# Rounding the second FFN weight behind the combination of group 0's delay weights instead of ahead of the choice of delays

### What is the reference?

```python
# attention: q from layernorm(x), k and v from ctx, 16 heads of 16
qf, kf = rfft(q, axis=1), rfft(k, axis=1)
corr = irfft(qf * conj(kf), n=512, axis=1).mean(axis=-1)
weights, delays = top_k(corr, 6)              # six delays for each sequence and head
w = softmax(weights)
out = sum_k w[k] * v[(t - delays[k]) % 512]   # a circular convolution of v with g
x = x + out @ Wo.T + bo
# feed-forward, with h = layernorm(x)
wq = clip(round(w * scale), -1, 1) / scale    # scale = 1 / mean(|w|); for w1 and w2
x = x + bitlinear(gelu(bitlinear(h, w1, b1)), w2, b2)
```

### Which lines change?

DVE's list keeps all its instructions. The two passes that round w2 (`quantise_weights(1)`) move from ahead of `choose(0)` to behind `combine_g(0)`. The rounding of w1 stays where it was.

```diff
             mean_weights()
             scale_weights()
             quantise_weights(0)
-            quantise_weights(1)
             choose(0)
             multiply(2, (0,))
             dve.wait_ge(s["late_in"], LATE)
             weigh(0)
             multiply(2, (1,))
             dve.tensor_copy(eye16[:], eye[:]).then_inc(s["consts"], 1)
             combine_g(0)
+            quantise_weights(1)
             part_b1()
             copy_g_spectrum(0)
             multiply(3)
```

### What did one profiled run look like?

How to read it: one execution, slowest core, us unless ns; L and a number is a source line. 1 busy time by engine, 2 the same in 40 slices (tenths; PEclk the granted TensorE clock), 3 DMA queues, 4 the chain that set the end, 5 groups by cost and what they waited for, 6 DMA issues and landing times.

```text
span 153.7 us, 2502 instructions
## 1 busy us (share of the span) xinstructions
PE 140.6 (91%) x742; PEld 97.7 (64%) x742; DVE 123.2 (80%) x316; ACT 94.1 (61%) x188; POOL 85.1 (55%) x152
## 2 busy tenths in 40 slices
PE   6789799999999759999999999899999699999881
PEld 2444698549745459675857987558666357566771
DVE  1769997999999994027479699998999989798971
ACT  3024758768430402321121793999999999999990
POOL 3045059969412660079956045695982555847771
PEclk9999999999999965999999999999999999999999
DMA  4999999605920069100000007704593998998943
GB/s 157 302 359 358 380 348 371 178 0 73 169 30 0 4 90 169 17 2 0 2 0 6 0 0 132 107 0 72 103 136 70 170 202 153 169 199 193 203 119 106
DMA packets 30321, 19.80 MB, mean 129 GB/s; under 512 B 17122, under 2 KB 29283, under 8 KB 30308
## 3 DMA queue, kind: packets, MB, share of 16 engines
q1 hardware_dynamic: 26084, 15.45, 37.8%
q0 software_dynamic: 4224, 4.19, 18.9%
HBM read 9.40 MB, written 2.10 MB: 75 GB/s over the span
## 4 chain that ended last, share of the span: by engine, by line
PE 28%; ACT 15%; issue 8%; DVE 5%; POOL 4%; DMA 3%; SPq 2%; POOLq 0%; ACTq 0%; DVEq 0%
PE psum L590 7%; PE psum L487 5%; PE psum L431 4%; ACT x_f L840 3%; ACT prod L840 3%; ACT wf L831 3%; DMA kv_f<-kv_f 3%; PE psum L603 2%; PE psum L500 2%; ACT xq L821 2%; PE psum L523 2%; PE psum L621 2%; POOL hr L1433 1%; PE psum L514 1%; POOL hm L1442 1%
## 5 line engine op out<-in xcount | busy, mean ns | idle before, releaser
L487 PE MATMUL psum<-wkv,c_f 128*128 128x512 f32 x56 | 25.4, 594 | 0.0
L1212 DVE TENSOR_REDUCE hmax<-wf 128x1 f32<-128x1025 f32 x16 | 19.4, 1217 | 1.9 <-ACT wf L831 1.9
L742 ACT COPY kv_f<-psum 128x512 f32<-128x512 f32 x16 | 9.2, 583 | 17.9 <-PE psum L487 14.8
L649 PE MATMUL psum<-w2q,kv_f 128*128 128x256 f16 x128 | 16.5, 273 | 2.6 <-DMA kv_f<-kv_f 1.7
L831 ACT ACTIVATE wf<-psum,xdeq 128x1024 f32<-128x1024 f32 x16 | 17.6, 1122 | 0.2 <-PE psum L623 0.2
L621 PE MATMUL psum<-w1q,xq_t 128*128 128x512 f16 x64 | 16.4, 379 | 0.8 <-issue 0.8
L487 PEld LDWEIGHTS psum<-wkv,c_f 128*128 128x128 f32 x56 | 10.3, 190 | 10.2 <-issue 10.0
L649 PEld LDWEIGHTS psum<-w2q,kv_f 128*128 128x128 f16 x128 | 11.9, 98 | 6.8 <-DMA kv_f<-kv_f 2.2
L500 PE MATMUL psum<-wq,x_f 128*128 128x256 f32 x64 | 15.1, 381 | 0.0
L603 PE MATMUL psum<-wo,out_t 128*128 128x256 f32 x64 | 14.8, 382 | 0.0
L590 PE MATMUL psum<-fold_signal,out_f 128*128 128x256 f32 x64 | 14.7, 381 | 0.0
(11 more groups left out here) (166 smaller groups left out, 316.9 us busy)
## 6 DMA issues: line engine op xcount, KB each, us to landing
ctx_in<-in_ctx SPq DMA_DIRECT2D x4, 512.0 KB, 7.3
res<-in_x SPq DMA_DIRECT2D x4, 512.0 KB, 6.8
res<-bo_all POOLq DMA_DIRECT2D x4, 512.0 KB, 6.9
res<-b_all POOLq DMA_DIRECT2D x4, 512.0 KB, 6.0
out<-res SPq DMA_DIRECT2D x16, 128.0 KB, 2.4
wf<-in_w_t SPq DMA_DIRECT2D x1, 1024.0 KB, 8.6
wf<-in_w_t SPq DMA_DIRECT2D x2, 512.0 KB, 10.7
wkv<-in_wkv_t SPq DMA_DIRECT2D x1, 512.0 KB, 6.6
```

The lines of the kernel that those rows point to most:

```text
L487: mm = pe.matmul(bank(K_BANKS + ft), c_f[:, c, ft * P:(ft + 1) * P], wkv[:, c, :], start=(c == 0), stop=(c == NC - 1))
L649: mm = pe.matmul(psum[:, Y_BANKS + t % 2, 0:D], hq_t[:, t % HQ, k, :], w2q[:, k, :], start=(k == 0), stop=(k == NK - 1))
L1212: dve.tensor_reduce(hmax[:, j:j + 1], hid_and_least[j], AX.X, ALU.max, apply_absolute_value=True).then_inc(s["hmax_made"], 1)
```

### How fast was the old version?

| what | value |
| --- | --- |
| time, median of 2 runs (lowest, highest) | 157.29 us (155.94, 158.63) |
| time of the profiled execution | 155.33 us |
| its span in the trace | 153.7 us |
| busy share of the span: PE, DVE, ACT, POOL | 91%, 80%, 61%, 55% |
| PE, correlations of group 0 (L514), start and length | 43.72 us, 1.91 us |
| PE, last spectrum of q for sequence 2 (L500), start and length | 50.83 us, 1.89 us |
| mean granted clock of PE | 0.978 |

### What was predicted before the run?

The prediction took DVE to set the pace around the change, with PE waiting once. The 2.73 us wait plus clock savings of 1.75, about 0.5 and about 0.9 us make about 6 us: from 157.29 to 151.0 us, between 148.8 and 153.8.

### Did it help?

New time over old: 0.975, so faster.

| | before | after |
| --- | --- | --- |
| median (lowest to highest, executions) | 155.84 us (152.5 to 158.63, 10) | 150.04 us (149.42 to 150.86, 11) |
| profiled execution, its span | 155.33 us, 153.7 us | 149.48 us, 147.9 us |
| mean granted clock of PE in it | 0.978 | 0.997 |

The kernel is faster: the ratio is 0.975, with a 95% interval of 0.9703 to 0.9798. That ratio counts undisturbed executions only, so it leaves out the longest ones of before and puts the gain at about 3.8 us; the medians of all executions are 5.80 us apart. The times after lie within 1.44 us of one another, those of before within 6.13 us.

The account below looks back on a forecast made before the run.

Parts of the forecast that it names:

- PE's wait: Ahead of turning g for group 0: PE's idle 2.73 us, waiting for the weights of g, goes.
- the clock behind it: PE's turn of g and 32 transforms: clock stays up, saving 1.75, about 0.5 and about 0.9 us.
- the weights ready at about 52.5 us: DVE's weights of g: done at about 52.5 us, as PE finishes the last spectrum of q.
- the two sets of 16 transforms: PE behind the turn of g: the sets, 3.78 and 2.56 us before, save 1.75 and about 0.5 us.
- The moved passes: DVE's rounding of w2, 2.24 plus 0.69 us, with gaps 2.97, fits into DVE's later idle time.
- the idle stretch: DVE's idle 6.95 us ahead of copying g's spectrum: some 3 us shorter, still with room for 2.97.
- The chain behind the turn: From the turn of g to the feed-forward block: waits run through PE, so the end moves by the same amount.

### Why was the prediction right?

The forecast was 151.0 us, between 148.8 and 153.8; measured were 150.04 us. The forecast gain was a sum of 5.88 us: 2.73 for PE's wait and 3.15 for the clock behind it. Taken from the profiled execution before, 155.33 us, that sum gives 149.45 us, and the profiled execution after took 149.48. The forecast itself is about 1 us high because it set out from 157.29 us, the median of two executions, where ten have 155.84; from 157.29 us the sum gives 151.4, not quite the 151.0 that was stated.

- **The main cause.** PE stood idle for 2.73 us, because the weights of g for group 0 came late from DVE, behind the rounding of w2, and PE's clock fell with that idle stretch. The change takes the wait away, and with it the fall. The kernel before with 12 idle-filling matmuls in that wait, and nothing else changed, took 152.65 us against 155.44 us beside it: 2.8 us are the clock. The 2.6 us from there to the 150.04 us after the change are the wait. Put back on PE alone, a wait of 2.70 us made the changed kernel take 154.72 us (152.18 to 155.57). The split into 2.8 and 2.6 us is rough, as the kernel before spread from 153.49 to 156.02 us in that comparison.
- **The wait goes.** The prediction had the weights ready at about 52.5 us, as PE ends the last spectrum of q; they were ready at 52.41 us, and PE's idle time ahead of the turn of g went from 2.73 us to nothing that the timeline shows.
- **The clock stays up.** Forecast were savings of 1.75 and 0.5 us on the two sets of 16 transforms and 0.9 us on the turn. Measured: 1.73 (3.78 to 2.05), 0.54 (2.56 to 2.02) and 0.84 us (1.91 to 1.07).
- **The moved passes cost nothing where they went.** They fit, and 1.74 us of DVE's idle time is left behind them. Here a term was mis-sized, without harm to the time: the prediction took them over at 2.97 us and had the idle stretch shrink by some 3 us, which would have left about 1 us. They took 2.0 us (55.96 to 57.96), because the first pass no longer overlaps an addition of 1.25 us on POOL: 1.28 us instead of 2.24. With that addition moved away in the kernel before, the pass took 1.29 us there too. The Trainium skill, page "SBUF — State Buffer", section "Who interferes with whom", says that DVE in certain fast modes and GpSimd lock each other out of a port pair for a whole instruction. The trace agrees in kind: POOL's addition had begun 0.10 us ahead of the pass and overlapped it by 1.15 us, and the pass took 0.95 us longer; that the ports were the cause is not shown.
- **All of it reaches the end.** The chain behind the turn runs through PE, as forecast, but for DVE's choice for group 1: the product behind the 32 transforms started 5.89 us earlier, the turn of g for group 1 5.88 us (84.41 to 78.53), and the span is 5.8 us shorter.
- **What the prediction did not see.** It took the time before for one number with one profile. The time is a mixture: in seven further executions of the kernel before it went with the mean clock, 155.34 to 156.02 us at 0.978 and 153.49 and 154.19 us at 0.989 and 0.987. Four of the first ten took 156.31 to 158.63 us; what made these longer still is not shown. The gain over a single execution of before therefore lies between about 2.5 us (152.5 us, the shortest) and 8.6 us (158.63 us, the longest). The sum of 5.88 us holds for the profiled case, in which the clock was at 0.50 from about 55.3 to 62 us.

### What carries over to other kernels?

Work without a near deadline (here the rounding of a weight first needed in the feed-forward block) does not belong ahead of a short chain on which PE waits; look for a stretch in which its engine idles for someone else and put it there. Where a stretch behind a wait of PE runs at the lower clock, count the wait twice: once as idle time, once as the slow matmuls behind it. If the wait cannot be removed, cheap matmuls into a free bank recover the second part, here 2.8 of 5.4 us.

### What did the runs show of the hardware that was not expected?

- **The same idle stretch need not cost the same in each execution.** With a wait of 2.7 us put back on PE the mean clock of the four executions was 0.999, 0.989 and twice 0.978, and the time 152.18, 153.92, 155.52 and 155.57 us. Only that of 153.92 us has a trace, so the wait and the place of the fall in the others are inferred. The place is not sure: with POOL's addition moved away, a part of the loss of an execution at 0.978 lay at its start, where PE had waited 1.92 us for wkv and eight matmuls took 5.40 us instead of 3.70. The Trainium skill, page "TensorE: Matmul & The Clock Gate", section "What's actually happening", says that the window over which PE's activity is watched runs freely and does not start afresh with a kernel. That the loss differs between executions of one kernel agrees with that; no run here shows the window itself.
- **The fall can come after the wait is over.** Before the change the clock was at 0.50 from about 55.3 us (0.82 on average from 55.0 to 55.5, 0.50 behind), as PE took up work at 55.45 us. With the wait put back on PE alone the turn of g still took 1.07 us, and with POOL's addition moved away (idle 2.21 us until 57.39) the clock was 1.00 until 59 us, 0.79 from 59 to 60 and 0.50 from 60 to 63. The slow matmuls are then not the first ones behind the gap, and the gap is to be looked for further ahead.
